# Front of a graph-attention kernel: the parts of eight graphs held, 29 product pairs moved behind the logits, two tiles a graph on GpSimd

### What does this kernel compute?

```python
h = jnp.maximum(_layernorm(x, axis=-1), 0.0)          # (16, 1024, 256)
Wh = jnp.einsum('bnf,of->bno', h, W)
ei = Wh @ a1
ej = Wh @ a2
att = ei[:, :, None] + ej[:, None, :]
att = _bn(att, g1, b1)                                # per node i, over graphs and j
att = jnp.where(att >= 0, att, ALPHA * att)
att = _bn(att, g2, b2)
att = jax.nn.softmax(att, axis=2)
att = att * adj
h_prime = jnp.einsum('bij,bjo->bio', att, Wh)
```

### What does the change do?

- The high and low parts of eight graphs are held, in buffers that are not yet in use in the front, so TensorE may turn and score graphs well ahead of their value pairs.
- Of each graph's 8 normalised tiles, tiles 6 and 7 are written by GpSimd, without the relu; the relu of that half is applied when `turned` is taken out.
- The order of work on each engine is written out. Value pairs fall behind by degrees: when `ef` of the last graph has run, 31 of 64 pairs are still to do; of these 17 stand on TensorE between the steps of the chain, and 13 between the counting products; ScalarE's `take` and VectorE's `wh_low` of them are placed likewise, and the stores.
- `turned` and `products` change their places in PSUM.

```diff
+ON_POOL = 2
...
+    homes = [rows16[:, 0:2], rows16[:, 2:4], in_half(flat(ahead["wh"][0])), in_half(flat(ahead["wh"][1])),
+             in_half(flat(early["own"][1])), rest16[:, 0:2], rest16[:, 2:4]]
+    hth = [in_half(ahead["eb"][0][:])[:, 0]] + [home[:, 0] for home in homes]
+    htl = [in_half(ahead["eb"][1][:])[:, 0]] + [home[:, 1] for home in homes]
+    HELD = len(hth)
...
+    def pool_values(e, b):
+
+        e.wait_ge(ln_shift, b + 1)
+        after(e, h_turned, b * 2)
+        for t in range(ON_ACT, T):
+            e.tensor_scalar(h[:, t, :], xin[b % XS][:, t, :], rstd[:, b % 2, t:t + 1], shift[:, b % 2, t:t + 1],
+                            ALU.mult, ALU.add).then_inc(hp_ready, 1)
...
+    def turned_low(e, b, k):
+
+        e.wait_ge(hth_ready, b * 2 + k + 1)
+        hi = hth[b % HELD][:, :, nodes(k)]
+        if k == 1 and ON_POOL:
+            e.scalar_tensor_tensor(htl[b % HELD][:, :, nodes(k)], turned[k][:], 0.0, hi, ALU.max, ALU.subtract).then_inc(htl_ready, 1)
+        else:
+            e.tensor_tensor(htl[b % HELD][:, :, nodes(k)], turned[k][:], hi, ALU.subtract).then_inc(htl_ready, 1)
...
+        if b >= HELD and k == 0:
+            e.wait_ge(wh_done, (b - HELD + 1) * G)
+            e.wait_ge(ef_graphs, b - HELD + 1)
...
         @block.tensor
         def _(e):
-            nodes["tensor"](e, tables["tensor_first"])
-            tables["tensor"](e)
...
+            turn(e, 12, 0)
+            ef(e, 11)
+            turn(e, 12, 1)
+            wh_pair(e, 7, 0)
+            wh_pair(e, 7, 1)
...
+            turn(e, 15, 0)
+            ef(e, 14)
+            turn(e, 15, 1)
+            wh_pair(e, 8, 1)
+            wh_pair(e, 8, 2)
+            ef(e, 15)
+            wh_pair(e, 8, 3)
+            wh_pair(e, 9, 0)
+            tables["sum_e"](e)
+            wh_pair(e, 9, 1)
+            wh_pair(e, 9, 2)
+            tables["sum_squares"](e)
+            wh_pair(e, 9, 3)
+            wh_pair(e, 10, 0)
+            wh_pair(e, 10, 1)
+            wh_pair(e, 10, 2)
+            tables["turn_tau"](e)
+            wh_pair(e, 10, 3)
+            wh_pair(e, 11, 0)
+            tables["turn_ends"](e)
+            wh_pair(e, 11, 1)
+            wh_pair(e, 11, 2)
+            tables["spread_ends"](e)
+            wh_pair(e, 11, 3)
+            wh_pair(e, 12, 0)
+            wh_pair(e, 12, 1)
+            wh_pair(e, 12, 2)
+            wh_pair(e, 12, 3)
+            tables["count"](e, 0, {5: (13, 0)})
+            tables["count"](e, 1, {3: (13, 1)})
+            tables["count"](e, 2, {0: (13, 2), 5: (13, 3)})
+            tables["count"](e, 3, {3: (14, 0)})
+            tables["count"](e, 4, {0: (14, 1), 5: (14, 2)})
+            tables["count"](e, 5, {3: (14, 3)})
+            tables["count"](e, 6, {2: (15, 0)})
+            tables["count"](e, 7, {0: (15, 1), 5: (15, 2)})
+            tables["count"](e, 8, {3: (15, 3)})
+            tables["count"](e, 9, {})
...
         @block.scalar
...
+            take(e, 12, 0)
+            take(e, 12, 1)
+            tables["sign"](e, 0, {1: ((12, 2),), 4: ((12, 3),)})
+            tables["sign"](e, 1, {7: ((13, 0), (13, 1))})
+            tables["sign"](e, 2, {4: ((13, 2),)})
+            tables["sign"](e, 3, {1: ((13, 3),), 7: ((14, 0),)})
```

More of the change, by code:

```diff
@@ new lines, in stats, with stats_end, weight_parts @@
+    def stats(e, b):
+        e.wait_ge(x_loaded[b % XS], (b // XS + 1) * 16)
+        for t in range(T):
+            e.bn_stats(st[:, t, :], xin[b % XS][:, t, :]).then_inc(ln_stats, 1)
+    def stats_end(e, b):
+        after(e, ln_shift, b)
+        row_stats_end(e, b, T, D, st, small, sums, ve, (ln_stats, ln_small, ln_var))
+    def weight_parts(e):
+        e.wait_ge(w_loaded, 48)
+        split(e, wt_hi[:], wt_lo[:], wt32[:], (w_hi_done, 1), w_lo_done)
+        e.wait_ge(u_done, 1)
+        e.tensor_copy(u32[:], u_ps).then_inc(u_copied, 1)
+        e.wait_ge(u_copied, 1)
+        split(e, u_parts[:, :, 0:2], u_parts[:, :, 2:4], u32[:], (w_hi_done, 2), w_lo_done)
@@ L224, in vector, with columns @@
+    def columns(e):
         e.wait_ge(ef_graphs, B)
@@ new lines, in take, with banks_taken @@
+    def take(e, b, g):
+        e.wait_ge(wh_done, b * G + g + 1)
+        if g == 0 and b >= 2:
+            e.wait_ge(wh_stored[b % 2], (b // 2) * 16)
+        if g in PLAIN:
+            plain, whole = tiles_of(wh, b, g, False)
+            e.activation(plain, whole, ACT.Copy).then_inc(plain_done, 1)
+        if g in LOW:
+            parts, whole = tiles_of(whs if b else wh, b, g, True)
+            e.activation(parts[:, :, 0, :] if b else parts, whole, ACT.Copy).then_inc(high_done, 1)
+    def banks_taken(e):
+        e.wait_ge(low_done, B)
@@ L276, in tensor @@
         e.wait_ge(consts, 5)
[L278 to L306, removed]
@@ L332, in nodes_programs, with turn @@
-    return dict(sync=sync, gpsimd=gpsimd, vector=vector, scalar=scalar, tensor=tensor, last_low=last_low, taken=taken)
+    def turn(e, b, k):
+        e.wait_ge(h_ready, b * ON_ACT + (T // 2 if k == 0 else ON_ACT))
+        if k == 1:
+            after(e, hp_ready, (b + 1) * ON_POOL)
+        after(e, htl_ready, (b - 1) * 2 + k + 1)
+        for t in range(T // 2):
+            for d in range(KD):
+                mm = e.transpose(turned[k][:, d, t * P:(t + 1) * P], h[:, k * T // 2 + t, d * P:(d + 1) * P], ident[:])
+        mm.then_inc(h_turned, 1)
@@ new lines, in products, with ef @@
+    def products(e, dst, parts):
+        for n, (ht, part) in enumerate(parts):
+            mm = e.matmul(dst[:, 0:part.shape[-1]], ht, part, start=(n == 0), stop=(n == len(parts) - 1), skip_group_check=True)
+        return mm
+    def ef(e, b):
+        e.wait_ge(htl_ready, (b + 1) * 2)
+        e.wait_ge(w_lo_done, 2)
+        for t in range(T):
+            tile = slice(t * P, (t + 1) * P)
+            terms = [part for k in range(KD) for part in (
+                (hth[b % HELD][:, k, tile], u_parts[:, k, :]), (htl[b % HELD][:, k, tile], u_parts[:, k, 0:2]))]
+            mm = products(e, ef_ps[:, b, t, :], terms)
+        mm.then_inc(ef_graphs, 1)
@@ new lines, in wh_pair @@
+    def wh_pair(e, b, g):
+        e.wait_ge(htl_ready, (b + 1) * 2)
+        if b * G + g >= BANKS:
+            after_pair(e, *divmod(b * G + g - BANKS, G))
+        for t in (g, g + G):
+            hi, lo = (part[b % HELD][:, :, t * P:(t + 1) * P] for part in (hth, htl))
+            terms = [part for k in range(KD) for part in (
+                (hi[:, k, :], wt_hi[:, k, :]), (hi[:, k, :], wt_lo[:, k, :]), (lo[:, k, :], wt_hi[:, k, :]))]
+            mm = products(e, bank_of(b, g)[:, t // G, :], terms)
+        mm.then_inc(wh_done, 1)
@@ L754, in front_block @@
         pair = first_logits["p_e"][:].rearrange("p (k n) -> p k n", k=2)
-        banks = {"turned": [pair, ps("a_turned1", [P, 2, 512])[:]], "products": ps("a_pw01", [P, 2, 512])[:], "last": ps("a_pw2", [P, 512])[:]}
-        nodes = nodes_programs(nc, ctx, S, x, wt, w, a12, keep, early, banks, wh_dram, wh_stored)
+        banks = {"turned": [ps(f"a_turned{k}", [P, 2, 512])[:] for k in range(2)], "products": pair, "last": ps("a_pw2", [P, 512])[:]}
+        nodes = nodes_programs(nc, ctx, S, x, wt, w, a12, keep, ahead, early, banks, wh_dram, wh_stored)
         tables = tables_programs(nc, ctx, S, vecs, keep, ahead, first_logits, banks, nodes, wh_stored, wh_dram, e_dram, tau_dram, adj_t)
@@ L767, in _ @@
         def _(e):
-            nodes["gpsimd"](e)
+            rstds, h_values = nodes["rstds"], nodes["pool_values"]
+            nodes["constants"](e)
+            rstds(e, 0)
+            h_values(e, 0)
+            rstds(e, 1)
+            h_values(e, 1)
+            rstds(e, 2)
+            rstds(e, 3)
+            h_values(e, 2)
+            rstds(e, 4)
+            h_values(e, 3)
+            h_values(e, 4)
+            rstds(e, 5)
+            rstds(e, 6)
+            h_values(e, 5)
+            rstds(e, 7)
+            h_values(e, 6)
+            h_values(e, 7)
+            rstds(e, 8)
+            rstds(e, 9)
+            h_values(e, 8)
+            rstds(e, 10)
+            h_values(e, 9)
+            rstds(e, 11)
+            h_values(e, 10)
+            h_values(e, 11)
+            rstds(e, 12)
+            rstds(e, 13)
+            h_values(e, 12)
+            h_values(e, 13)
+            rstds(e, 14)
+            rstds(e, 15)
+            h_values(e, 14)
+            h_values(e, 15)
             tables["gpsimd"](e)
@@ new lines, in _ @@
+            ef(e, 1)
+            turn(e, 2, 1)
+            wh_pair(e, 1, 0)
+            turn(e, 3, 0)
+            wh_pair(e, 1, 1)
+            wh_pair(e, 1, 2)
+            ef(e, 2)
+            turn(e, 3, 1)
+            wh_pair(e, 1, 3)
+            turn(e, 4, 0)
+            wh_pair(e, 2, 0)
+            wh_pair(e, 2, 1)
+            ef(e, 3)
+            turn(e, 4, 1)
+            wh_pair(e, 2, 2)
+            turn(e, 5, 0)
+            wh_pair(e, 2, 3)
+            wh_pair(e, 3, 0)
+            ef(e, 4)
@@ new lines, in _ @@
```

(250 more changed lines are left out.)

329 lines of the change are left out of this document (171 added, 158 removed).

### Where does the old version spend its time?

How to read it: one execution, slowest core, us unless ns; L and a number is a source line. 1 busy time by engine, 2 the same in 40 slices (tenths; PEclk the granted TensorE clock), 3 DMA queues, 4 the chain that set the end, 5 groups by cost and what they waited for, 6 DMA issues and landing times. The chain is left out here.

```text
span 961.9 us, 15541 instructions; the slowest of 8 cores (948.2 to 961.9 us)
## 1 busy us (share of the span) xinstructions
PE 866.0 (90%) x6000; PEld 526.3 (55%) x6000; DVE 790.8 (82%) x1216; ACT 678.8 (71%) x806; POOL 282.3 (29%) x144
## 2 busy tenths in 40 slices
PE   2899996782998999999999999999949999999998
PEld 2789995662443444444444444444425655766787
DVE  4677767998989999999998999999768846768852
ACT  3899992994986899898888888888454353353640
POOL 1111110000443444344344434344211031333420
PEclk9999998555899999999999999999968999999999
DMA  8488844567476688887889888777240002213001
GB/s 238 125 254 259 254 167 150 179 157 224 143 200 217 197 273 252 238 245 239 241 262 275 239 242 214 207 234 256 94 103 19 23 1 66 67 44 110 2 23 67
DMA packets 59610, 163.49 MB, mean 170 GB/s; under 512 B 5648, under 2 KB 28688, under 8 KB 55440
## 3 DMA queue, kind: packets, MB, share of 16 engines
q1 hardware_dynamic: 56944, 158.31, 52.9%
q0 software_dynamic: 2592, 4.20, 3.1%
HBM read 147.61 MB, written 19.07 MB: 173 GB/s over the span
## 5 line engine op out<-in xcount | busy, mean ns | idle before, releaser
L970 PE MATMUL c_p_u<-c_masked,wh 128*128 128x512 f32 x904 | 398.2, 598 | 7.7 <-DVE c_masked L1215 6.0
L970 PEld LDWEIGHTS c_p_u<-c_masked,wh 128*128 128x128 f32 x904 | 171.3, 191 | 213.9 <-issue 205.1
L919 POOL TENSOR_TENSOR c_acc<-c_acc,c_prob 128x1024 f32<-128x1024 f32 x48 | 134.4, 2801 | 195.1 <-ACT c_prob L1065 132.0
L1065 ACT ACTIVATE c_prob<-c_y,exp_bias,bend_sign 128x1024 f32<-128x1024 f32 x128 | 157.0, 1232 | 34.9 <-DVE c_masked L1215 21.3
L1215 DVE TENSOR_TENSOR c_masked<-c_prob,adjr 128x1024 f32<-128x1024 f32 x128 | 167.7, 1328 | 2.8 <-issue 1.6
L1202 DVE SCALAR_TENSOR_TENSOR c_y<-c_p_e,line_scale,c_y 128x1024 f32<-128x1024 f32 x127 | 156.2, 1263 | 5.6 <-ACT c_y L1047 5.0
L1047 ACT ACTIVATE c_y<-eb,relu_bias,relu_scale 128x1024 f32<-128x1024 f32 x125 | 152.4, 1232 | 1.6
L288 PE MATMUL a_pw<-a_wt_hi,d_adjt 128*128 128x256 f16 x512 | 89.7, 277 | 4.7 <-DVE d_adjt L198 2.5
L288 PE MATMUL a_pw<-a_wt_lo,d_adjt 128*128 128x256 f16 x256 | 71.0, 277 | 0.0
L919 POOL TENSOR_TENSOR c_acc<-c_prob 128x1024 f32<-128x1024 f32 x16 | 46.3, 2891 | 62.4 <-ACT c_prob L1065 62.4
L486 ACT ACTIVATE b_signs<-b_tb,ecol 128x1024 bf16<-128x1024 f32 x48 | 51.0, 1137 | 11.6 <-DMA b_tb<-tau_dram 10.9
(11 more groups left out here) (398 smaller groups left out, 1568.9 us busy)
## 6 DMA issues: line engine op xcount, KB each, us to landing
adjr<-in_adj_t SPq DMA_DIRECT2D x128, 512.0 KB, 8.0
wh_dram<-d_adjt SPq DMA_DIRECT2D x16, 1024.0 KB, 11.2
wh<-wh_dram SPq DMA_DIRECT2D x16, 1024.0 KB, 11.8
d_zx<-in_x SPq DMA_DIRECT2D x8, 1024.0 KB, 9.6
b_tb<-tau_dram SPq DMA_DIRECT2D x16, 512.0 KB, 4.8
eb<-e_dram SPq DMA_DIRECT2D x16, 512.0 KB, 7.2
adjr<-in_adj SPq DMA_DIRECT2D x16, 512.0 KB, 3.4
c_rinv_all<-z_dram SPq DMA_DIRECT2D x15, 512.0 KB, 5.9
```

The lines of the kernel that those rows point to most:

```text
L919: e.tensor_tensor(acc[:, b % 2, :], first, prob[:, g % PR, :], ALU.add).then_inc(acc_done, 1)
L970: mm = e.matmul(p_u[:, o, half(h)], w, p, start=(t == 0 and n < 2), stop=(t == T - 1 and n >= len(terms) - 2), skip_group_check=True)
L1065: e.activation(prob[:, g % PR, :], y[:, g % YR, :], ACT.Exp, bias=shift[:, t, b:b + 1], scale=sg[:, t:t + 1]).then_inc(exp_done, 1)
```

### How fast was the old version?

| what | us |
|---|---|
| time, median of 3 (lowest, highest) | 962.69 (961.68, 965.49) |
| profiled execution, slowest core, span | 961.9 |
| all cores, spans | 948.2 to 961.9 |
| busy over the span: PE, DVE, ACT, POOL | 866.0, 790.8, 678.8, 282.3 |
| scores of the last graph in their columns (first step of the chain done) | about 153 |
| first slices of the counting | about 169 |
| counting ends, last chain begins | about 224 |
| attention's products run without gaps from | about 244 |

### What happened to the run time?

Change in run time: -1.3%.

| | before | after |
|---|---|---|
| time, median of the runs (lowest, highest), us | 964.09 (961.68, 1023.33), 4 runs | 949.62 (946.69, 955.03), 4 runs |
| ratio to before, 95% interval | | 0.9873, 0.9835 to 0.9911 |
| profiled execution, slowest core, span, us | 961.9 | 953.2 |
| spans of the cores, us | 948.2 to 961.9 | 929.7 to 953.2 |
| last scores in their columns, us | 152.4 (150.1 to 155.5) | 126.6 (121.2 to 129.2) |

What follows compares the result with a forecast made beforehand. With TensorE and ScalarE relieved, VectorE at 6.2 us a graph was taken as the limit up to the last scores. 28 - 5 - 8 - 1 gave 14 to 15 us off 962.69: 948 us, range 934 to 961.

Steps and rivals of the forecast that it cites:

- The graphs' stage: Ahead of the last scores: VectorE becomes the limit, last scores near 124 us instead of 153, a gain of 28 us.
- a start of some 20 us: Time ahead of the 16 graphs at VectorE's 6.2 us each, in the estimate of last scores near 124 us.
- The sum: Whole kernel: 28 - 5 - 8 - 1 = 14 to 15 us off 962.69.
- the give-back: Behind the last scores, part of the gain is lost again: 5, 8 and 1 us.
- The number of pairs: 31 value pairs leave the stretch ahead of the last scores, about 40 us of TensorE; 17 then precede the counting, 13 follow.
- The chain: Between last scores and counting, 16 us before: 17 pairs, 22 us of TensorE, lie between its steps; plus 5 us.
- The counting: Stage of comparisons and signs: 14 more takes on full ScalarE, four low parts on VectorE; about 53 us becomes 61, plus 8.
- The clock: TensorE's clock, 0.50 in the counting before: expected high for most of it through wide products in the chain; 1 us charged.
- The way to the other side: Clock stays 0.50 through the counting, 17 us more, and late GpSimd tiles keep half the gain: about 975 us; slower 0.10.
- the first gain: The 28 us by which the last scores were to come sooner.
- Behind the front: The kernel after the front, following the counting: claimed unchanged.

### Why was the prediction right, and where its reasons were not?

**The main cause of the outcome.** Neither half of the change makes the gain alone. With the deferral alone (GpSimd's tiles put back on ScalarE) the kernel took 0.9963 of its time, with GpSimd's tiles alone (every pair in its old place) 0.9939, with both 0.9873. Before, TensorE and ScalarE were both full at 8.0 us a graph, 39.5 and 38.8 of 40 us. Deferral alone relieves TensorE and runs into ScalarE (39.6 of 40, TensorE 34.6); GpSimd's tiles alone relieve ScalarE and run into TensorE (40.0 of 40). Together the last scores came at 126.6 us instead of 152.4. The deferral alone brought them to 136.1 and GpSimd's tiles alone to 147.4; the latter kernel also keeps finer waits of the changed one (a graph's first turn waits for four normalised tiles and not for eight), so its 5.0 us are not GpSimd's for certain. Of the 25.8 us the deferral's price was 12.1: from the last scores to the first comparison 21.4 us instead of 16.2, and from there to the end of the counting 60.8 instead of 53.9. 13.7 us are left at the counting's end, and 1.3%, about 12 us, in the time.

**The graphs' stage, forecast 28 us, measured 25.8: right in kind, slightly too large.** The forecast took VectorE as the next limit, at 6.2 us a graph without a gap. In the changed kernel it was busy 33 to 38 of 40 us on the eight cores. On the core with the fewest waits the last scores came at 121.2 us, on the others at 124.3 to 129.2: there ScalarE waited 1.4 to 3.3 us for one store of products, at about 62 us; on a core with 2.9 us of it TensorE then stood idle for 2.4 us and its granted clock was 0.50 for the next 6 us. That this wait makes these cores later is read from the eight cores and not shown by a run of its own. The forecast had no such wait and no fall of the clock in this stage. Its own figures, 6.2 us a graph and a start of some 20 us, also give 119 us and not the 124 that it went on with. The sum came near partly by luck: 2.2 us too much here meet 1.9 us too much in the give-back.

**The number of pairs: miscounted, without effect.** The forecast had 31 pairs leave the stretch ahead of the last scores and 13 stand in the counting. It is 29 that lie behind the last scores (the scores, and not the logits as the title has it), and four lay there before, so 25 left, 32 us of TensorE and not 40; 12 stand in the counting. As the limit was taken to be VectorE, the sum did not use the 40. Of the 17 pairs behind the scores and ahead of the counting four stood there before, so 13 are new.

**The chain, forecast 5 us for the 17 pairs between its steps, measured 5.2 to the first comparison: the reason right, the price larger.** The first comparison is not where the counting gets going. TensorE's first counting product came 23.9 us behind the last scores on every core of every kernel with 17 pairs ahead of it, and 17.1 and 17.6 us behind them in the two kernels with four: 6.8 us later, with TensorE busy 22.9 of the 23.9 us at the full clock. The late stores, for which the forecast had no term, delay the first comparison alone: with seven eighths of their bytes taken away it came 18.5 us behind the scores instead of 21.4, the first counting product still 23.9, and the counting ended 1.2 us sooner. No run leaves out these 17 pairs by themselves, so the 6.8 us rest on the kernels with 17 and with four.

**The counting, forecast 8 us for ScalarE's takes, measured 6.9: the size was near, half of the reason missing.** This is the step that failed. ScalarE was full, as forecast: 57.0 us from its first sign to its last without a gap on core 0, 51.7 before. But with the 14 takes cut to a sixteenth the counting still took 60.1 us, with the 12 pairs cut to a sixth 61.0, with both cut 58.2, against 60.8 in the changed kernel and 53.9 before. ScalarE and TensorE were each loaded up to some 60 us. The forecast gave TensorE's pairs 1 us in all and put the rest on ScalarE. What is left with both cut is not the takes or the pairs of the counting: counted from the last scores the counting then ended 78.9 us behind them, 8.8 later than before, and 6.8 of these are the late start.

**The clock: right in the counting, not looked at ahead of it.** A high clock into the counting was expected. On core 0 it stood at 1.00 from 146 to 182 us, as long as pairs came and a few microseconds more, and at 0.50 behind them; from the first counting product to the end of the counting it was 0.80 to 0.83 on six cores, and 0.72 and 0.73 on the two cores whose counting took 68.7 and 67.5 us, where it fell in between. With the 12 pairs cut to a sixth it fell at about 153 us, and was 0.51 from 152 to 182 us. So the pairs pay for a part of themselves: with them the clock at which the counting products beside them run is high. An estimate of what they would cost without it: at 0.50 one pair took 2.5 us on the first of these two cores, so 12 would take 30 us, and TensorE, busy 43.7 of 53.9 us in the counting before, had 10 idle.

**The way to the other side** was a clock of 0.50 through the counting and tiles of GpSimd so late that half of the first gain is lost. Neither came, and its terms (14 gained, 5, 8 and 17 given back) add up to about 979 us, not to the 975 that were given.

**Behind the front: right.** From the counting's end to the first logit every kernel took 14.0 us, within 0.1.

### What carries over to other kernels?

Where two engines are both full, price a change by the second one: relief that left ScalarE full gave 0.4%, relief that left TensorE full 0.6%, both together 1.3%. Work that is put "into the gaps" of a later stage loads every engine on its way (product, take, low part, store), and each has to be added up against that stage's length; here three engines came out within 3 us of one another, and no single cut showed the cost. Measure such a stage from a mark that the change can't move for one engine alone, here the last scores: the first comparison moved by 2.9 us when stores were cut, and the work behind it hardly moved. And count the moved instructions of both kernels from the same point, as some may have stood behind it already.

### What did the runs show of the hardware that was not expected?

- TensorE busy 39.49 of 40 us was not full: with ScalarE relieved (and finer waits between the engines), the same work ran 5.0 us faster over the stage. The weight loads' busy time, 36.13 against 37.16 us, told it better.
- With the counting's 7-column products and only a sixth of the wide ones TensorE was busy 22.8 of 30 us and had a clock of 0.51; with all the wide ones (and small takes) it was busy 29.4 of 30 and had 1.00.
- One wait of ScalarE for a store, 2.9 us, left TensorE idle for 2.4 us, and its granted clock was then 0.50 from 66 to 72 us. On the eight cores the last scores came later where that wait was longer: none 121.2 us, 1.4 to 1.9 us 124.3 to 125.1, 2.8 to 3.3 us 128.1 to 129.2.
- A tile of 128x256 with two factors by row took GpSimd 558 ns, ScalarE 595 to 611. VectorE's statistics, with GpSimd at work on twice as much beside them, took 409 to 415 ns, against 409 and 410 before.
- The same instructions ahead of the scores ended 3 us apart from one profiled execution or chip to the next (123.3 to 126.6 us in the median core), and 8 us apart between the cores of one.
